# The third feed-forward's last down products and the next attention's first transposes and queries are moved in the order of two engines

## The diff under test

TensorE's down products of batch 3 no longer stand behind the transposes of batch 4: they follow directly on those of batch 2, once ScalarE's copy is there. The transposes of batch 4 come behind the attention's first input transposes, those of batch 5 and the down products of batch 4 behind its first queries, and batches 6 and 7 with the down products of 5, 6 and 7 where 6 and 7 were. The fills there shrink: six to three ahead of the attention, and three behind the inputs and three behind the queries go. ScalarE's copies of the transposes move likewise.

```diff
--- before.py
+++ after.py
@@ -920,7 +920,7 @@
                     act(Z[:, b, :], X[:, b, :], ACT.Identity, scale=-1.0,
                         bias=meanvar[:, b, 0:1]).then_inc(s_z_ready, 1)
 
-            def attention(l, hd, qscale, obias, units_before, early=None, between=None, behind=None):
+            def attention(l, hd, qscale, obias, units_before, early=None, between=None, behind=None, beside=None):
                 def inputs(g):
                     eng.wait_ge(s_zt_psum, ZTN[l] + g + 1)
                     evac(half(ZT, g), cols((TB[0] if l == 2 else SBK[0], OB[1])[g]), s_zt)
@@ -945,6 +945,8 @@
                     evac(V3[:, HB:B, :, 0:H3.e].rearrange("p b h e -> p (b h) e"),
                          SBK[3][0:S, :].rearrange("p (k e) -> p k e", e=H3.e), s_v)
                     deviations(0)
+                else:
+                    beside()
                 queries(0)
                 if l == 2:
                     inputs(1)
@@ -1105,11 +1107,10 @@
             h2_transposed(range(0, 4))
             f4_abs(5, NB4)
             nc.scalar.preload_act_table(ACT.Exp)
-            h2_transposed(range(4, 6))
 
 
             attention(6, H3, float(H3.e) ** -0.5, None, H1.units,
-                      behind=lambda: h2_transposed(range(6, 8)))
+                      behind=lambda: h2_transposed(range(5, 8)), beside=lambda: h2_transposed(range(4, 5)))
 
 
             nc.scalar.preload_act_table(ACT.Gelu)
@@ -2091,7 +2092,8 @@
                                   start=(c == 0 and i == 0), stop=(c == 2), skip_group_check=True)
                 last.then_inc(s_f0_o, 1)
 
-            def attention(l, hd, wq, wo, kb, kname, vc, vname, vcount, units_before, x_before, behind=None):
+            def attention(l, hd, wq, wo, kb, kname, vc, vname, vcount, units_before, x_before, behind=None,
+                          beside=None):
                 qn = 2 * (l // 4)
 
                 def inputs(g):
@@ -2115,12 +2117,14 @@
                 inputs(0)
                 if l == 2:
                     values_of(W3T[:, 2, :], SBK[3], 1)
-                keep_busy(3, SBK[2])
+                    keep_busy(3, SBK[2])
+                else:
+                    beside(0)
                 queries(0)
                 if l == 2:
                     eng.wait_ge(s_v, 4)
                 else:
-                    keep_busy(3, SBK[2])
+                    beside(1)
                 eng.wait_ge(kname, B)
                 if l == 2:
                     eng.wait_ge(s_x_ready, XR[2])
@@ -2418,11 +2422,9 @@
 
             eng.wait_ge(s_wf2t, 4)
             eng.wait_ge(s_wint, 1)
-            def last_of_f2(b):
+            def transposed2(b):
                 if b == 2:
                     eng.wait_ge(s_h_ready, 22)
-                if b == 4:
-                    keep_busy(6, SBK[0])
                 if b < 6:
                     eng.wait_ge(s_f4_done, 2 + b // 2 + 1)
                 else:
@@ -2436,20 +2438,28 @@
                 for c in range(3):
                     last = tr(TB[b % 2][:, c * P:(c + 1) * P], H2P[b // HB][:, b % HB, c * P:(c + 1) * P], ident[:, :])
                 last.then_inc(s_h2t_psum, 1)
-                if b >= 1:
+
+            transposed2(0)
+            for b in range(1, HB):
+                transposed2(b)
+                down2(b - 1)
+            down2(HB - 1)
+            keep_busy(3, SBK[0])
+
+            def beside_scores(n):
+                transposed2(HB + n)
+                if n == 1:
+                    down2(HB)
+
+            def end_of_f2():
+                for b in (6, 7):
+                    transposed2(b)
                     down2(b - 1)
-
-            for b in range(6):
-                last_of_f2(b)
-
-            def end_of_f2():
-                last_of_f2(6)
-                last_of_f2(7)
                 down2(B - 1)
 
             eng.wait_ge(s_w3q, 1)
             attention(6, H3, W3T[:, 0, :], W3T[:, 3, :], KB3, s_kb3, VC3, s_vc3_placed, 16 * N_PLACE3,
-                      H1.units, XR[6], end_of_f2)
+                      H1.units, XR[6], end_of_f2, beside_scores)
 
 
             eng.wait_ge(s_a_sub, 2 * (H1.units + H3.units))
```

## The computation

```python
def _L2_ffn_ref(x, w_gate, w_up, w_down):
    # fp4_linear(x, w): both sides quantized to FP4 in blocks of 16 along k
    gate = fp4_linear(x, w_gate)
    y = fp4_linear(x, w_up)
    h = jax.nn.silu(gate) * y                      # 8 x 128 x 352
    return fp4_linear(h, w_down)

def _L3_xattn_ref(query, kv_source, w_q, w_k, w_v, w_o):
    q = (query @ w_q.T).reshape(B, T_q, N_HEADS, HEAD_DIM)
    k = (kv_source @ w_k.T).reshape(B, T_kv, N_HEADS, HEAD_DIM)
    v = (kv_source @ w_v.T).reshape(B, T_kv, N_HEADS, HEAD_DIM)
    attn = jax.nn.softmax(jnp.einsum('bqhd,bkhd->bhqk', q, k) * HEAD_DIM ** -0.5, axis=-1)
    out = jnp.einsum('bhqk,bkhd->bqhd', attn, v).reshape(B, T_q, D_MODEL)
    return out @ w_o.T
...
x = x + jnp.tanh(g_ffn[2]) * _L2_ffn_ref(_layernorm(x, axis=-1), ...)
x = x + jnp.tanh(g_xattn[3]) * _L3_xattn_ref(_layernorm(x, axis=-1), ctx_1024, ...)
```

## Where the time went without the edit

| what | value |
|---|---|
| median of 3 runs | 238.8 us (238.66 to 239.11) |
| profiled execution | 238.89 us, span 237.1 us |
| busy in the span: PE, DVE, ACT, POOL | 204.0, 185.5, 139.3, 76.4 us |
| PE busy in 154.1 to 160.0 us | 3.71 of 5.90 us, granted clock 1.00 |
| PE busy in 160.0 to 166.0 us | 5.83 of 6.00 us, granted clock 1.00 |
| PE busy in 83.0 to 88.9 us | 3.50 of 5.90 us, granted clock 1.00 |
| PE busy in 88.9 to 94.8 us | 4.66 of 5.90 us, granted clock 0.71 |

### Profiler output for the unedited kernel

One profiled execution on the slowest core, in us unless ns is written; L12 is line 12 of the kernel. 1 busy time (PEld: TensorE's weight loads), 2 busy tenths in 40 slices (PEclk: granted clock), 3 DMA queues, 4 the chain that ended last, 5 costly groups with the idle time before them and its releaser, 6 DMA issues.

```text
span 237.1 us, 4072 instructions
## 1 busy us (share of the span) xinstructions
PE 204.0 (86%) x1434; PEld 146.1 (62%) x1434; DVE 185.5 (78%) x505; ACT 139.3 (59%) x267; POOL 76.4 (32%) x106
## 2 busy tenths in 40 slices
PE   6978897899899857787899788769999999999895
PEld 3664454665788524444499476645767888774375
DVE  4489899978974889996648879967896888478882
ACT  6567898768867473961523644443666755644640
POOL 5143250186698694024204510334020002021300
PEclk9999999999999997999999999999999999999999
DMA  5565303322221000000000000000000000000002
GB/s 152 136 179 146 106 1 28 31 11 16 15 14 13 0 0 0 3 0 0 1 4 0 0 3 0 0 0 0 3 0 3 1 0 3 0 3 0 0 0 88
DMA packets 25874, 5.69 MB, mean 24 GB/s; under 512 B 17806, under 2 KB 25599, under 8 KB 25855
## 3 DMA queue, kind: packets, MB, share of 16 engines
q1 hardware_dynamic: 25855, 5.45, 11.8%
HBM read 4.23 MB, written 0.52 MB: 20 GB/s over the span
## 4 chain that ended last, share of the span: by engine, by line
PE 49%; DVE 31%; ACT 10%; issue 5%; POOL 3%; DVEq 0%; POOLq 0%; ACTq 0%
PE OB L2177 10%; PE TB L2151 5%; PE SB L1884 4%; PE SB L2138 4%; ACT H L1124 2%; PE OB L1884 2%; DVE HQ L1677 2%; DVE H L1308 2%; DVE hm L1158 2%; DVE HQ L1686 2%; DVE f4a L1158 2%; DVE HC L1684 2%; PE OB L2414 1%; PE OB L2197 1%; PE OB L2498 1%
## 5 line engine op out<-in xcount | busy, mean ns | idle before, releaser
L1884 PE MATMUL SB<-identb 128*128 128x512 bf16 x110 | 28.8, 379 | 1.1 <-ACT H L1124 1.1
L745 ACT ACTIVATE HQ<-TB 128x512 f32<-128x512 f32 (+1 forms) x36 | 18.9, 527 | 17.9 <-PE TB L2151 17.4
L2177 PEld LDWEIGHTS OB<-VC,HQ 128*128 128x128 f32 x240 | 27.9, 192 | 2.0 <-ACT HQ L745 1.2
L2177 PE MATMUL OB<-VC,HQ 128*128 128x81 f32 (+2 forms) x240 | 28.6, 273 | 0.2
L1378 DVE TENSOR_REDUCE mxu<-SB 128x8 f32<-128x616 f32 x24 | 18.0, 792 | 7.8 <-PE SB L2138 7.8
L602 POOL TENSOR_SCALAR veps<-meanvar 128x4 f32<-128x4 f32 x9 | 2.8, 316 | 63.5 <-DVE meanvar L1163 63.5
L2151 PE MATMUL TB<-ident,SP 128*128 128x128 f32 x120 | 17.4, 276 | 1.4
L963 ACT ACTIVATE SP<-SP,rstd 128x616 f32<-128x616 f32 x24 | 18.0, 801 | 0.4 <-DVE SP L1384 0.4
L1384 DVE TENSOR_TENSOR SP<-SB,mxu 128x616 f32<-128x616 f32 x24 | 18.0, 791 | 0.0
L1884 PE MATMUL OB<-identb 128*128 128x512 bf16 x44 | 14.4, 422 | 2.2 <-POOL identb L594 2.2
L2151 PEld LDWEIGHTS TB<-ident,SP 128*128 128x128 f32 x120 | 13.3, 142 | 4.4 <-issue 4.4
(11 more groups left out here) (417 smaller groups left out, 528.8 us busy)
## 6 DMA issues: line engine op xcount, KB each, us to landing
X<-in_x SPq DMA_DIRECT2D x2, 256.0 KB, 3.7
C<-in_ctx SPq DMA_DIRECT2D x2, 154.0 KB
WF<-in_L_ffn_w_gate SPq DMA_DIRECT2D x2, 128.0 KB, 2.5
WF<-in_L_ffn_w_up SPq DMA_DIRECT2D x2, 128.0 KB, 2.4
WF<-in_L_ffn_w_gate SPq DMA_DIRECT2D x1, 256.0 KB, 2.8
WF<-in_L_ffn_w_up SPq DMA_DIRECT2D x1, 256.0 KB, 3.2
WF<-in_L_ffn_w_down SPq DMA_DIRECT2D x1, 256.0 KB, 4.1
WIN<-in_L_ffn_W_in SPq DMA_DIRECT2D x1, 256.0 KB
```

The source lines that it names most:

```text
L745: act(dst, src, ACT.Copy).then_inc(name, 1)
L1884: mm(bank_[:, :], identb[:, :], identb[:, :].unsqueeze(1).to_broadcast([P, 4, P]), start=True, stop=True)
L2177: last = mm(copies_of(hd, i, at, k), PTT[:, u % 2, i * hd.ch + c, :], vc[:, u * hd.ub + i, c, 0:k].unsqueeze(1).to_broadcast([P, hd.copies ...
```

## A guess before measuring

One chain handed from engine to engine was taken as the bound: update 2.7 us earlier, the order behind it kept, maxima 2.6 to 2.7 earlier, everything later following; 238.8 - 2.6 = 236.2 us, range 235.7 to 237.1.

## Timing with the edit

The kernel now needs 1.2% less time.

The changed kernel took 236.11 us (median of 4 runs, 235.84 to 236.12) against 238.96 us of the kernel before on the same chip (4 runs, 238.66 to 239.19): 2.85 us less, a ratio of 0.9879 with a 95% interval of 0.9862 to 0.9896. The profiled execution took 236.12 us with a span of 234.3 us, against 238.89 and 237.1 before, 2.8 less in both; TensorE's mean granted clock was 0.993 in both profiled executions.

A forecast was written before the change was run, and what follows sets the result against it.

The forecast's parts named there:

- one sum: Stretch from VectorE's first residual update to the maxima: both moves priced together, maxima 2.6 to 2.7 us earlier, 238.8 - 2.6 = 236.2.
- the update start when VectorE's own rounding ends: VectorE's first residual update: no more wait for the fourth batch's down products, start about 158.3 instead of 161.03, 2.7 earlier.
- The small cost behind the queries: TensorE between queries and scores: three transposes and six down products make it 2.12 instead of 1.91, costing 0.1 to 0.2.
- Forecast for the maxima: VectorE's maxima in the attention: start at 163.4 instead of 166.09, 2.6 to 2.7 us earlier.
- both sides: TensorE's chain through the queries and VectorE's work from update to maxima: each said to give maxima at 163.4.
- the 5.06 from update to maxima: Time from VectorE's update to its maxima in the kernel before, 0.28 of it idle.
- 158.3 + 4.78: VectorE's own side: update at about 158.3, maxima at best 5.06 - 0.28 = 4.78 later.
- The slow way: TensorE's clock: fewer fills might drop it to half speed, losing 3.4, giving 239.6 us; chance of any slower result 0.03.
- The smaller risk: POOL's product stretched beside VectorE's update, delaying the queries; a smaller loss than the clock's, no size or separate chance given.

## Looking back

### Why the prediction was right, and where a size was off

**Main cause.** The gain of 2.85 us (238.96 to 236.11) is, nearly all of it, a wait in TensorE's fixed order that is gone. Before, the down products of batch 3, whose operand ScalarE had ready at 156.73, stood behind batch 4's transposes, which wait for POOL's last full product (end 159.73); VectorE idled 2.78 for them, and the first scores of the next attention started at 165.16. After, VectorE's update starts at 158.15 and the scores at 162.41. With that one wait put back into the changed kernel, and fills in it so that the clock held, the scores start at 165.00 and the time is 239.10 us beside 239.43 for the kernel before, a ratio whose interval (0.9967 to 1.0009) holds 1. So the wait carries 2.59 of the 2.75 by which the scores came earlier; the other 0.16 came with the rest of the change.

In the trace of the kernel before, TensorE's own rows show the wait: batch 4's transposes, the down products of batch 3 behind them, and the attention's first transposes:

```profile
159.78 0.55 PE L2437 MATMUL TB<-ident,SG 128*128 128x128 f32 x3 [1.60 <-POOL SG L714]
...
160.16 0.83 PE L2414 MATMUL OB<-WD2T,A 128*128 128x128 f32 x6
...
161.93 0.63 PE L1893 MATMUL SB<-ident,X 128*128 128x128 f32 x4
```

**The order rule.** The Trainium skill's page "TensorE: Matmul & The Clock Gate", in Part 2, "Step-by-step: what each phase is for", says that TensorE's matmuls stay in program order and only weight loads are pulled ahead. The trace agrees: the down products of batch 3 waited from 156.73 to 160.16 behind fills and transposes that they do not depend on.

**Both moves were needed, as the prediction had it in one sum.** It let the update start when VectorE's own rounding ends (forecast 158.3, measured 158.15) and let the order behind it be free of POOL. With the down products of batch 3 moved alone the kernel took 239.14 us beside 239.23: the X transposes still stood behind POOL's transposes and started 2.93 after the update instead of 0.89 (in an execution whose clock was low until then). With only batch 5's transposes and batch 4's down products moved behind the queries it took 239.29: VectorE still idled 2.77 ahead of the update. Neither move shows a gain beyond its interval; the whole change brings 2.85.

**The small cost behind the queries.** Three transposes and six down products were forecast to put the scores 2.12 after the queries instead of 1.91, a cost of 0.1 to 0.2. Measured: 162.41 - 160.36 = 2.05, a cost of 0.14. Forecast for the maxima was 163.4, measured 163.35; forecast for the time 236.2, measured 236.11. The 163.4 was said to come from both sides, but the terms do not add up to it: an update at 158.3, the 5.06 from update to maxima, and 0.1 to 0.2 give about 163.5 through TensorE, and 158.3 + 4.78 gives 163.1 for VectorE's own work. Measured were 5.20 from update to maxima (5.06 + 0.14), with VectorE idle 0.44 for the scores, so TensorE's side decided. That the sum met the time so closely is in part luck: the update came 0.15 earlier than forecast.

**The slow way was real in kind, and mis-sized.** The prediction's strongest rival was a fall of TensorE's clock through fewer fills, priced at 3.4 us and 239.6 us in all. It did not happen: the granted clock was 1.00 from 148 to 172 us, and TensorE was busy 4.55 of the 5.90 us from 154.1 to 160.0, against 3.71 before, since real work filled the gap. But fewer fills in a longer wait can cost the clock: with the fills of the kernel before cut to three and nothing moved, TensorE idled 2.25 in the traced execution, the granted clock was 0.76 from 160 to 166 us, and the median was 240.17 us beside 239.23 (two of seven executions were as short as before). What was mis-sized is the price, which took twice the stretch of low clock seen earlier in the kernel. With the wait put back into the changed kernel and no fills in it, TensorE idled 2.88, the same six microseconds averaged 0.75, and that cost 1.10 us: scores at 166.10 instead of 165.00 with fills. The price was three times too high, for two reasons. The stretch of low clock came once and not twice (an estimate from the rows, 154.1 to 166 us): 0.03 x 5.90 + 0.25 x 6.00 = 1.68 us of full clock were lost, as much as in the one stretch seen earlier (0.29 x 5.90 = 1.71). And of these 1.68 only 1.10 reached the chain, whose work on VectorE and ScalarE was no longer than with fills (the update 0.75 and the copy behind the X transposes 0.60 in both).

**The smaller risk, POOL's product stretched beside VectorE's update,** did not show: POOL's product took 1.39 us beside the update and the statistics after it, and 1.39 before.

### What to carry to other kernels

When an engine runs a fixed list, look in the timeline for work whose operand has been ready for microseconds and that stands behind an instruction waiting for another engine; then follow the result to its next user, and see whether that user's engine is still held behind the same wait, because moving only the first piece gains little (here 0.2 to 0.3 of 2.85 us, not clear of the spread). Price the move by the next bound: here it was VectorE's own rounding, whose end could be read off as the update's start minus its idle time. Fills that end inside a wait cost nothing on the chain here (nine fewer gained nothing), but before they are cut, see that real work takes their place in TensorE's idle time.

### What the runs showed of the hardware that was not expected

- With nine fills fewer and nothing else changed, five of seven executions took 240.12 to 240.69 us and two 238.65 and 238.80. In the traces TensorE had idled 1.60 for POOL's product with no fall of the granted clock, and 2.25 and 2.88 with one; six identical down products took 0.94 at full clock (2.4 GHz) and 1.65 behind the longer idle time, in a stretch partly at half (1.2 GHz). The same page of the Trainium skill, Part 1, "What's actually happening", says that the throttled state is the default and that activity releases it; the traces of these runs agree, with a mean granted clock of 0.75 and 0.76 over 160 to 166 us there against 1.00 with the fills in place.
- Idle time alone does not tell when the clock falls. In the trace of the kernel before with batch 3's down products moved, TensorE's list and its waits ahead of the change are those of the kernel before (idle 0.96 and 0.79 in both), all 1.27 us later, and yet the granted clock was 0.71 from 154.1 to 160.0 us, against 1.00. Of the 28 executions of the kernel before on the chip of most experiments, six had a mean clock of 0.986 or less.
- The kernel before was slower in executions whose mean granted clock was 1.00 (239.14 to 239.59 us, 13 of 28) than in those at 0.993 (238.32 to 238.82, 9 of 28). The one stretch of 0.71 in the kernel before (88.9 to 94.8 us) takes 0.29 x 5.90 of 237.1, or 0.007, off the mean; by this estimate an execution at 1.00 had no such stretch, and was slower all the same. No execution at 1.00 was traced, so what costs that half microsecond is open.
